# Spreading 512 row maxima over 128 partitions: a store to HBM and a broadcast load in place of diagonals, an f32 matmul and a copy

## What was changed

For each chunk, VectorE no longer builds four diagonal matrices from `nm`, TensorE no longer multiplies them with a matrix of ones, and ScalarE no longer copies the product to `mrow`. Instead the queue that loads the `ein` blocks (SyncE) stores the four columns of `nm` to 512 consecutive floats in HBM, waits until they have landed, and loads them back to all 128 partitions of `mrow`. This comes between the chunk's first and second `ein` load.

```diff
-    dg = at("dg", 512, F32, 192 * K)
...
+        def load_m(s):
+            sync.wait_ge(dve_nm, s + 1)
+            with nc.allow_non_contiguous_dma(reason="512 maxima"):
+                sync.dma_start(out=m_dram[s].rearrange("(r p) -> p r", p=128), in_=nm[:, 4 * s:4 * s + 4]).then_inc(st_m, 16)
+            if s >= 2:
+                sync.wait_ge(dve_sub, _n_plain(s - 1))
+            else:
+                sync.wait_ge(pe_tx, NTT)
+            sync.wait_ge(st_m, 16 * (s + 1))
+            sync.dma_start(out=mrow[:, (s % 2) * 512:(s % 2 + 1) * 512],
+                           in_=m_dram[s:s + 1, :].partition_broadcast(128)).then_inc(ld_m[s % 2], 16)
+
         for s in range(NCH):
             for pos, (t, turned) in enumerate(FILL[s]):
                 g = 8 * s + pos
+                if pos == 1:
+                    load_m(s)
...
-        def spread_m(s):
-            tensor.wait_ge(dve_dg, s + 1)
-            if s:
-                tensor.wait_ge(act_mr, s)
-            else:
-                tensor.wait_ge(act_tf, NTT)
-            tensor.matmul(ptf[0][:], onesf[:], dg[:], start=True, stop=True).then_inc(pe_mr, 1)
...
-                        if n == 8:
-                            spread_m(0)
...
-                    if seg == 0 and s + 1 < NCH:
-                        spread_m(s + 1)
...
-        def keep_m(s):
-            scalar.wait_ge(pe_mr, s + 1)
-            if s >= 2:
-                scalar.wait_ge(dve_sub, _n_plain(s - 1))
-            scalar.copy(out=mrow[:, (s % 2) * 512:(s % 2 + 1) * 512], in_=ptf[0][:]).then_inc(act_mr, 1)
...
-        def spread(s):
-            vector.wait_ge(dve_nm, s + 1)
...
-            for r in range(4):
-                ins = vector.tensor_scalar(out=dg[:, r * 128:(r + 1) * 128], in0=identf[:],
-                                           scalar1=nm[:, 4 * s + r:4 * s + r + 1], scalar2=None, op0=ALU.mult)
-            ins.then_inc(dve_dg, 1)
 
         def less(s, pos):
...
             vector.wait_ge(ld_e[g % 3], 16 * (g // 3 + 1))
-            vector.wait_ge(act_mr, s + 1)
+            vector.wait_ge(ld_m[s % 2], 16 * (s // 2 + 1))
...
+    "m_h": ([NCH, 512], F32),
```

More of the change, by code:

```diff
@@ L173, in _n_plain, with stage_attn @@
     return sum(r + 1 for r in range(s))
-def stage_attn(ctx, x_dram, xn_dram, e_dram, x1p_dram, s1_dram):
+def stage_attn(ctx, x_dram, xn_dram, e_dram, x1p_dram, s1_dram, m_dram):
     nc, bl, es = ctx.nc, ctx.block, ctx.es
@@ L252, in stage_attn @@
     pe_tx, pe_f, pe_tf, pe_e, pe_ct = sem("pe_tx"), sem("pe_f"), sem("pe_tf"), sem("pe_e"), sem("pe_ct")
-    pe_mr, pe_t, pe_z, pe_c = sem("pe_mr"), sem("pe_t"), sem("pe_z"), sem("pe_c")
+    pe_t, pe_z, pe_c = sem("pe_t"), sem("pe_z"), sem("pe_c")
     act_sq, act_fe, act_tf = sem("act_sq"), sem("act_fe"), sem("act_tf")
-    act_mr, act_x = sem("act_mr"), sem("act_x")
+    act_x = sem("act_x")
+    st_m = sem("st_m")
+    ld_m = [sem("ld_m%d" % b) for b in range(2)]
     dve_st, dve_ag, dve_rs, dve_n, dve_tx = sem("dve_st"), sem("dve_ag"), sem("dve_rs"), sem("dve_n"), sem("dve_tx")
-    dve_mx, dve_cm, dve_ct, dve_nm, dve_dg = sem("dve_mx"), sem("dve_cm"), sem("dve_ct"), sem("dve_nm"), sem("dve_dg")
+    dve_mx, dve_cm, dve_ct, dve_nm = sem("dve_mx"), sem("dve_cm"), sem("dve_ct"), sem("dve_nm")
     dve_sub, dve_te = sem("dve_sub"), sem("dve_te")
@@ L703, in act_prog @@
                     if q == NCH - 1:
-                        if n == 8:
-                            keep_m(0)
                         for pos in range(8):
@@ L709, in act_prog @@
         for s in range(1, NCH):
-            keep_m(s)
             for pos in range(8):
@@ L891, in dve_prog @@
                             shift(0)
-                            spread(0)
                         for pos in range(8):
@@ L897, in dve_prog @@
                             shift(a)
-        spread(1)
         for s in range(NCH):
@@ L918, in dve_prog @@
                     item(s + 1, n)
-            if s + 2 < NCH:
-                spread(s + 2)
             if s == NCH - 1:
@@ L926, in stage_attn @@
     es_ps.close()
-    ctx.at = dict(a1=a1, warm=warm, epsc=epsc, st_xT=st_xT, st_s=st_s, st_o=st_o, pe_t=pe_t, pe_c=pe_c, pe_mr=pe_mr, act_mr=act_mr,
+    ctx.at = dict(a1=a1, warm=warm, epsc=epsc, st_xT=st_xT, st_s=st_s, st_o=st_o, pe_t=pe_t, pe_c=pe_c, act_tf=act_tf,
                   dve_te=dve_te, dve_ct=dve_ct, dve_inv=dve_inv, dve_o=dve_o, dve_a=dve_a, dve_a1=dve_a1, gp_b=gp_b, gp_z=gp_z)
@@ L1199, in layer2 @@
                     tensor.wait_ge(dve_2, 8)
-                    tensor.wait_ge(att["act_mr"], NCH)
+                    tensor.wait_ge(att["act_tf"], NTT)
                     tensor.wait_ge(att["dve_inv"], NCH)
@@ L1751, in build @@
         ctx.t.update(dram)
-        stage_attn(ctx, ctx.t["d_x"], ctx.t["d_xnC_h"], ctx.t["d_e_h"], ctx.t["d_x1p_h"], ctx.t["d_s1_h"])
+        stage_attn(ctx, ctx.t["d_x"], ctx.t["d_xnC_h"], ctx.t["d_e_h"], ctx.t["d_x1p_h"], ctx.t["d_s1_h"], ctx.t["d_m_h"])
         place_fg(ctx)
```

## What the kernel has to compute

```python
xn = _layernorm(x)
f = xn @ W + b                                   # 4096 x 1024
e = f @ f.T + clip(|s - t|, 0, 10) * 0.01        # 4096 x 4096
a = softmax(e, axis=-1)                          # exp(e - row maximum) / sum
x = x + a @ f + ffn(xn)                          # ffn: width 4096, weights alpha * sign(w)
# layer 1: rotor memory and tree-gated FFN, untouched by the change
```

## Where the time went without the edit

| what | value |
| --- | --- |
| time, median of 3 runs | 2626.82 us (2621.85 to 2858.8) |
| the profiled execution | 2613.9 us |
| its span on the slowest core (all cores) | 2612.3 us (2592.8 to 2612.3) |
| TensorE busy in the span | 2500.4 us, 96% |
| VectorE, ScalarE, GpSimd busy | 47%, 28%, 18% |
| DMA: mean rate, all queues | 118 GB/s |
| chain that ended last, TensorE's share | 82% |

### One profiled run, no edit

How to read it: one execution, slowest core, us unless ns; L and a number is a source line. 1 busy time by engine, 2 the same in 40 slices (tenths; PEclk the granted TensorE clock), 3 DMA queues, 4 the chain that set the end, 5 groups by cost and what they waited for, 6 DMA issues and landing times.

```text
span 2612.3 us, 33653 instructions; the slowest of 8 cores (2592.8 to 2612.3 us)
## 1 busy us (share of the span) xinstructions
PE 2500.4 (96%) x12336; PEld 1166.1 (45%) x12336; DVE 1220.3 (47%) x1407; ACT 742.5 (28%) x1084; POOL 482.6 (18%) x527
## 2 busy tenths in 40 slices
PE   6999997899997979999999999999998999999998
PEld 3554443444443434444444444444443444444443
DVE  5656644433444515534252130311278755775572
ACT  2455554333222204701423313122130121112110
POOL 1111110345667761000000000000003211221100
PEclk9999998999998989999999999999999999999999
DMA  8677745676666557243115221202531012201210
GB/s 196 186 208 208 184 159 201 210 218 210 229 181 187 182 188 160 54 102 97 37 61 99 63 77 37 81 21 77 121 85 69 29 65 81 80 22 63 79 65 33
DMA packets 135713, 307.37 MB, mean 118 GB/s; under 512 B 41728, under 2 KB 74880, under 8 KB 126336
## 3 DMA queue, kind: packets, MB, share of 16 engines
q1 hardware_dynamic: 93376, 189.33, 22.3%
q0 software_dynamic: 39872, 111.68, 17.9%
q10 hardware_dynamic: 2304, 4.20, 0.4%
HBM read 235.97 MB, written 109.05 MB: 132 GB/s over the span
## 4 chain that ended last, share of the span: by engine, by line
PE 82%; DMA 5%; issue 4%; POOL 4%; DVE 3%; ACT 2%; DVEq 0%; ACTq 0%; POOLq 0%; SPq 0%
PE ff_po L1190 17%; PE ff_ph L1172 16%; PE at_fe L537 9%; PE fg_ps L1541 8%; PE at_fe L572 8%; PE fg_po L1579 4%; PE fg_pm L1579 4%; PE at_fe L523 4%; DMA at_xr<-x 4%; PE fg_ps L1517 3%; PE fg_pm L1586 2%; PE fg_po L1586 2%; ACT at_a L658 1%; POOL at_zp L360 1%; PE fg_pm L1554 1%
## 5 line engine op out<-in xcount | busy, mean ns | idle before, releaser
L572 PE MATMUL at_fe<-at_fT,at_aT 128*128 128x512 bf16 x2048 | 459.4, 384 | 18.5 <-DVE at_xr L850 12.7
L1172 PE MATMUL ff_ph<-ff_xc,ff_sw 128*128 128x512 bf16 x2048 | 444.1, 379 | 3.8 <-ACT ff_hC L1233 3.8
L1190 PE MATMUL ff_po<-ff_sw,ff_hC 128*128 128x512 fp8e4 x2048 | 447.2, 379 | 0.3 <-ACT ff_sw L1225 0.3
L572 PEld LDWEIGHTS at_fe<-at_fT,at_aT 128*128 128x128 bf16 x2048 | 200.5, 99 | 257.4 <-issue 33.1
L1172 PEld LDWEIGHTS ff_ph<-ff_xc,ff_sw 128*128 128x128 fp8e4 x2048 | 199.7, 98 | 245.4 <-issue 6.5
L1190 PEld LDWEIGHTS ff_po<-ff_sw,ff_hC 128*128 128x128 bf16 x2048 | 199.3, 98 | 236.9 <-issue 1.4
L1233 ACT ACTIVATE ff_hC<-ff_ph,ff_b,at_a 128x512 bf16<-128x512 f32 x256 | 198.3, 777 | 263.3 <-PE ff_ph L1172 263.1
L537 PE MATMUL at_fe<-at_fC 128*128 128x512 bf16 x1152 | 267.8, 390 | 2.0 <-ACT at_fC L684 1.0
L1541 PE MATMUL fg_ps<-fg_xn,fg_win 128*128 128x512 bf16 x1024 | 230.1, 379 | 0.0
L1613 ACT ACTIVATE fg_acts<-fg_ps,fg_binc 128x512 bf16<-128x512 f32 x128 | 87.1, 687 | 455.2 <-DVE fg_dec L1697 448.2
L537 PEld LDWEIGHTS at_fe<-at_fC 128*128 128x128 bf16 x1152 | 112.7, 100 | 133.2 <-issue 14.4
(11 more groups left out here) (148 smaller groups left out, 2583.7 us busy)
## 6 DMA issues: line engine op xcount, KB each, us to landing
at_ein<-e_h SPq DMA_DIRECT2D x64, 1024.0 KB, 7.2
e_h<-at_est POOLq DMA_DIRECT2D x72, 512.0 KB, 5.9
at_xt<-x SPq DMA_DIRECT2D x32, 512.0 KB, 6.2
at_xr<-x POOLq DMA_DIRECT2D x32, 512.0 KB, 6.7
x1p_h<-at_xr POOLq DMA_DIRECT2D x32, 512.0 KB, 5.1
ff_xo<-x1p_h SPq DMA_DIRECT2D x32, 512.0 KB, 4.8
x_h<-ff_xo SPq DMA_DIRECT2D x32, 512.0 KB, 2.9
fg_xo<-x_h SPq DMA_DIRECT2D x32, 512.0 KB, 6.6
```

What stands on the lines that cost most here:

```text
L572: ins = tensor.matmul(pfe[i % 2][:, n * 512:(n + 1) * 512], aT[s % 2][:, t * 2048 + b * 512 + r * 128:t * 2048 + b * 512 + (r + 1) * 128], ...
L1172: ins = tensor.matmul(ph[r % 2][:], sw1[:, o:o + 128], xc[:, (q % 2) * 4096 + k * 512:(q % 2) * 4096 + (k + 1) * 512], start=(k == 0), sto ...
L1190: ins = tensor.matmul(po[i % 2][:, n * 512:(n + 1) * 512], hC(q)[:, j * 512 + s * 128:j * 512 + (s + 1) * 128], sw2[:, j * 1024 + n * 512: ...
```

## Forecast, written ahead of the run

The prediction took TensorE to bound the attention's second half: 8.2 + 2.3 + 1 = about 11 us saved, the added store and load hidden. From 2626.8 us it expected about 2615 us, 2602 to 2628 us in 8 cases of 10.

## On the chip

Slower: a run takes 4.0% more time than it did.

| what | before | after |
| --- | --- | --- |
| ratio of times, after to before | | 1.0395, interval 1.0233 to 1.0557 |
| the undisturbed executions | 2621.85 and 2626.82 us | 2718.46 and 2737.49 us |
| span of the profiled execution | 2612.3 us | 2735.9 us |
| mean granted TensorE clock on that core | 0.984 | 0.963 |
| first and last start of a matmul of `a @ f` | 465.2 to 996.0 us | 484.0 to 1112.7 us |

Some executions of either kernel ran with one die at a lower clock; the ratio leaves them out. The kernel became 4% slower. The last matmul of the attention starts 116.7 us later, out of 123.6 us by which the span grew: all but 7 us of the loss arise in the attention, where the change acts.

A forecast was written before the change was run, and what follows sets the result against it.

The forecast's parts named there:

- the landing time of the store: SyncE's ein queue, each chunk: the small store lands within the time of the 1 MB load before it, 7.3 us.
- The row's way back: Load of the stored maxima from HBM to all partitions, on the ein queue: estimated at some 3 us more.
- where the cost falls: Ein queue: the stop delays the second load by a few microseconds at most, three buffers hide it, TensorE gets no new wait.
- The gain: Second half of the attention: removed TensorE work and waits come off the end almost whole, about 11 us, 0.4% of the span.
- the matmul pairs: TensorE's eight f32 spreadings in the attention, two matmuls each: 1.02 us a pair, 8.2 us saved.
- the wait for the diagonals: TensorE's wait in the attention for VectorE's diagonal matrices: 2.3 us saved.
- a part of the copies: Last step of the attention's first half: 1 us counted of ScalarE's 4.7 us of copies and VectorE's 8.9 us of products.
- The rival: Ein queue: stop not hidden, eight chunks lose 7.3 us each, 58 us added, about 2673 us; slower by over 2%: 0.02.

## Afterwards

### Why the prediction was wrong

**The outcome and its cause.** The prediction was 2615 us (2602 to 2628), within 2% of before; the undisturbed executions took 2718 and 2737 us, 4.0% more (3.3% in a second timing). The cause is the store of the 512 maxima as 512 pieces of 4 bytes side by side in HBM. Added alone to the kernel before, on another engine's queue and with nobody waiting for it, it cost 2.9%; the same pieces laid 256 bytes apart, and so spread over 128 KB, cost nothing (0.999). Side by side, a store of 2 KB was under way for 20.5 us in the median (added alone on SyncE's queue, which waited for it); apart, on ScalarE's queue, 2.7 us.

**The failed step: the landing time of the store.** The prediction took the landing of the 1 MB load ahead of it, 7.3 us, as a bound for a transfer of 2 KB. In the kernel after, the queue waited 170.6 us for seven such stores, 24.4 us each. Bytes were the wrong measure; no row of before held a write in tiny neighbouring pieces, so none could bound it, and the range should have said so. The row's way back was put at 3 us, an estimate with no row behind it; the broadcast load took 7.0 us in the median (6.4 to 15.8).

**The second failed step: where the cost falls.** The prediction looked only at the queue that stands still, and asked whether three buffers hide the stop. The stop turned out not to be the main cost: the store with the stop cost 2.4%, without it 2.9%; and with the store cut to 128 pieces of 16 bytes, seven stops of 6.9 us were left and the time was that of before (0.9992). What the long stop and the load right behind it add to the store, in a change that cost 3.3 to 4.0%, wasn't separated. What does harm is that transfers of all queues crawl while the store is under way. In the kernel after, from 549 to 572 us, GpSimd's queue held 65.6% of the DMA engines' time with 0.68 MB, and its `xr` load, the rows of `x` to which the result is added, took 17.5 us. So two supplies of the attention come late, the `ein` blocks (11.5 us to landing, 7.2 before) and `xr`, and GpSimd's waits for `xr` went from 130.3 to 245.4 us. `xr` was close to the path already: before, VectorE waited 138.0 us for it through GpSimd. A third load on that queue, `w1n` for the feed-forward stage, went from 12.2 to 15.7 us; from 540 to 640 us the chain that ended last holds `xr` loads for 43.0% and a `w1n` load for 24.2%. The Trainium skill says, in "DMA: Bandwidth & Descriptors", "Rules for kernel authors", that spreading DMAs over issuing engines doesn't help, as all run on the same 16 DMA engines; the trace agrees, an `ein` load on SyncE's queue took 22.7 us beside the store on ScalarE's.

**How it reaches the end.** During the store TensorE still has work: from 549 to 572 us it is busy for 22.4 of 23 us, and it runs short afterwards, busy for 40.0 of the 51 us from 573 to 624. Over the whole kernel it waits longer: for ScalarE's exponentials 94.9 us (36.4 before), for VectorE's row update 41.2 us (12.7 before). The mean granted clock from 370 to 940 us fell from 0.94 to 0.88, between its levels of 1.2 and 2.4 GHz; in the same stretch TensorE's busy time fell from 504.6 to 438.4 us. The clock's part is an estimate from the 2048 matmuls of `a @ f`: busy 479.4 us where they were busy 459.4, with a median of 379 ns in both, so some 20 us of the 124; most of the rest is waiting.

**The gain.** About 11 us was forecast from the matmul pairs, the wait for the diagonals and a part of the copies. With the store made harmless by 16-byte pieces, everything that the change removes removed, and one 0.6 us copy per chunk added, the kernel took 0.9992 of before (0.9964 to 1.0021), against the 0.996 that 11 us would be. The full gain lies just outside that interval; the last matmul of the attention started at 990.2 us against 996.0. That TensorE is not the stage's only bound may be why no more is seen: in that kernel's chain from 560 to 700 us, `xr` loads hold 30.8% and the matmuls 23.3%. How much each holds back wasn't separated.

**The rival.** The prediction's own slower case, 58 us lost by a stop that isn't hidden, had the right sign, half the size and the wrong mechanism: a stop of 7 us per chunk is hidden, and what is lost comes through the slowed DMA engines.

The Trainium skill states in the same page, "Specifications", that transfers under 512 bytes make the DMA engine read, modify and write. That small writes are dear by their size alone the runs do not bear out: 512 pieces of 4 bytes, spread, landed in 2.7 us and cost nothing. That neighbours wait for one another would fit it, but no run here shows such a read, and none tells neighbouring bytes from a small region of HBM.

### What to carry to other kernels

Cost a small store by its pieces and where they lie, not by its bytes: look at whether the last dimension is contiguous on both sides, and make the pieces longer if it isn't: with 16 bytes instead of 4 the whole change cost nothing. Giving the pieces room in HBM made the store harmless too, but nobody read them back here. A store that nobody waits for can still slow the kernel, since it slows every queue's transfers; so ask which loads are already near the chain that ends last. And when a layout is moved out of a DMA, don't pay for it in an operand that is read 36 times: one copy per chunk was enough.

### What the runs showed of the hardware

- 512 writes of 4 bytes into one run of 2 KB in HBM: 10.8 to 25.1 us to landing, median 20.5. The same writes 256 bytes apart: 2.3 to 6.1, median 2.7. As 128 writes of 16 bytes into 2 KB: 5.7 to 10.8, median 6.7. The first two differ in the issuing queue too, but both queues' stores of adjacent pieces slowed the kernel alike.
- While the adjacent writes are under way, other queues' large transfers crawl: two 1 MB loads took 22.7 us (median) instead of 6.2 beside the spread writes.
- A broadcast load of one 2 KB row to 128 partitions (256 KB) per chunk costs this kernel nothing measurable (1.0011).
- An f32 operand of VectorE with a stride of 16 bytes in its innermost dimension makes a 128 x 2048 addition take 3.87 us instead of 2.29. The Trainium skill, "SBUF — State Buffer", "Specifications (TRN2)", speaks of 16-byte lines in SBUF, with a penalty whenever an access goes to a new line. This case agrees, every element here being in a new one; the edit also gave both operands a dimension more, and that wasn't tried by itself.
